# The last step of a softmax sum by an accumulating DMA, one set of denominators, and queries made later in even heads

## The chip, the cores and the metric

One core of a Trainium2 chip runs the kernel. The metric is the time of one execution in device microseconds, as the median of several runs. A profile is one further execution, recorded by the hardware profiler. The engines are TensorE (PE; its weight loads are PEld), VectorE (DVE), ScalarE (ACT), GpSimd (POOL) and SyncE (SP, which here only issues DMAs). Each runs its own program in order and meets the others through semaphores.

## The reference, cut to what matters

Two transformer layers over 2048 tokens of width 128: a gated linear attention and a mixture of eight experts, then the layer that the change is in, attention with 16 query heads and one shared head of keys and values, and at last a feed-forward.

```python
q = (x @ Wq + bq).reshape(B, S, H, DK)          # S 2048, H 16, DK 64
k = x @ Wk + bk
v = x @ Wv + bv
scores = jnp.einsum('bshd,btd->bhst', q, k) / np.sqrt(DK)
w = jax.nn.softmax(scores, axis=-1)
out = jnp.einsum('bhst,btd->bshd', w, v).reshape(B, S, H * DV)
return out @ Wo + bo
```

## The kernel before

The attention goes over the queries in 4 blocks of 512, and in each block over 16 heads: 64 passes, called heads here, in one run. In the code a head has a number `c` from 0 to 23 and a `turn`; eight heads are a group, and group ends and starts have extra work. In one head the scores of all 2048 keys for 512 queries are made transposed (keys on partitions) in eight steps `j`, each of 128 x 1024 values: two tiles of keys by 512 queries. ScalarE turns each step into exponentials in `pr[:, j]` (`exp_step`, L667).

Four strands of work run through a head, staggered over neighbours:

- The row maxima of a head are needed before its exponentials. While head c runs, TensorE makes rough products for head c + 1 in pairs 4 to 7 and for head c + 2 in pairs 0 to 3 (`max_pair`, L1420), and VectorE reduces each pair (`pair_max`, L1032). When pair 7 of head c + 1 is reduced, VectorE makes the row maximum (`row_max`, L1039), and SyncE sends it out to DRAM and back, spread over all partitions, into `minus_max` (L355, L357). ScalarE then places it in PSUM ahead of every odd step (`place_max`, L676), and TensorE adds the products to it (`scores_high`, `scores_low`); in even steps TensorE adds it by a matmul.
- The queries of heads c + 2 and c + 3 are made in every even head: TensorE `make_queries` (L1474, two matmuls), ScalarE `save_query` twice (L661), SyncE doubles the high halves to the other 64 partitions (L320), VectorE `low_query` twice (L1046), SyncE doubles the low halves (L338). 31 heads do so. VectorE's order in such a head is: `pair_max` 4, 5, `add_output`, `pair_max` 6, `low_query` twice, `pair_max` 7, `row_max`, `pair_max` 0 of head c + 2. SyncE's is: two doublings of high halves, two of low halves, then the row maximum out and back.
- The exponentials times the values: `weigh_values` (L1434), quarter 3 of head c - 1 and quarters 0 to 2 of head c. ScalarE's `save_output` (L686) and VectorE's `add_output` (L1053) take the sum of head c - 1 out of PSUM; quarter 0 of head c waits for them.
- The denominators: GpSimd adds the eight steps into `acc`, 128 x 1024, seven adds a head (`sum_probabilities`, L518), with two buffers. At the end of the next head TensorE sums `acc` over its partitions (`denominators`, `sum_columns`, L1447), 2 halves in 4 quarters each, 8 matmuls with a weight load each, listed as 16 instructions in the views. VectorE adds the result to `den`. In four heads of a group GpSimd also normalises a pair of outputs (L532).

`pr` has one buffer for each step, so ScalarE's exponential of the next head waits until the values and the sums have read the old one (L671, L672).

In head 6 of a group TensorE also projects the group before (`project_group`, L1459), and in head 7 it turns it back.

Of the kernel before, what the change touches and what calls it, by code (L numbers as in the profile page):

```python
# [5 lines left out]
ALU = mybir.AluOpType  # L6
# [11 lines left out]
HEADS = 16  # L18
# [13 lines left out]
STEPS = KT // 2  # L32
# [6 lines left out]
GROUP = 8  # L39
PAIRS = GROUP // 2  # L40
# [21 lines left out]
def build(nc, io, out):  # L62
    with ExitStack() as ctx:
# [3 lines left out]
        def sem(name):  # L67
            return ctx.enter_context(nc.semaphore(name))
# [93 lines left out]
        pr = sb("pr", [P, STEPS, 2, BT])  # L162
        acc = sb("acc", [P, 2, 2, BT])
# [12 lines left out]
        def bank(b):  # L176
# [15 lines left out]
         gt_psum, act1_ready, hid_ready, down_psum, down_added, kp_psum, khh_ready, kh_ready, kl_ready, vp_psum, v_copied, v_ready,  # L192
         bo_added, q_psum, qh_ready, ql_ready, st_ready, p_ready, pv_done, pool_acc, mx_ready, mx_free,
         rowmax_ready, max_out, o_copied, o_added, den_psum, den_added, rden_ready, rden_out,
         share_in, spread, shifted, normed, pj_psum, ot_ready, tp_psum, wo_added, b2_added, ff_psum, ff_ready,
         fo_psum, fo_added, y_out, wq_scaled, placed, keys_swapped) = (sem(n) for n in """
            w_first w_in consts pool_step dve_step xn_ready xnT_psum xnT_ready var_ready rstd_ready ab_exp
# [4 lines left out]
            down_psum down_added kp_psum khh_ready kh_ready kl_ready vp_psum v_copied v_ready bo_added q_psum qh_ready ql_ready  # L202
            st_ready p_ready pv_done pool_acc mx_ready mx_free rowmax_ready max_out o_copied o_added
            den_psum den_added rden_ready rden_out share_in spread shifted normed pj_psum ot_ready tp_psum wo_added
            b2_added ff_psum ff_ready fo_psum fo_added y_out wq_scaled placed keys_swapped""".split())
        x_in = [sem(f"x_in{b}") for b in range(NB)]
# [25 lines left out]
        NF = FF // P  # L232
        ADDS = STEPS - 1

# [11 lines left out]
        def follow(turn, c):  # L246

            return min(2, ALL - 1 - (HEADS * turn + c)) if isinstance(turn, int) else 2
# [138 lines left out]
        def _(pool):  # L387
# [130 lines left out]
            def sum_probabilities(turn, c, steps):  # L518
                for j in steps:
# [6 lines left out]
                    else:  # L526
# [3 lines left out]
                                            ALU.add).then_inc(pool_acc, 1)  # L530

            def normalise_pair(group, parity, k):  # L532

                pool.wait_ge(share_in, group * 32 + 32)
                pool.wait_ge(o_added, group * GROUP + 2 * k + 2)
                nc.gpsimd.tensor_tensor(osum[:, parity, k, :], share[:, k, :], osum[:, parity, k, :],
                                        ALU.mult).then_inc(normed, 1)
# [15 lines left out]
            def head(turn, c):  # L553
                if closing(turn) and 1 <= c % GROUP < NB:
                    rsqrt_rows(4, c % GROUP - 1)
                    shift_rows(c % GROUP - 1)
                if follow(turn, c):
                    sum_probabilities(turn, c, range(1, 4))
                    if c >= GROUP and 2 <= c % GROUP < 2 + PAIRS:
                        normalise_pair(turn * 2 + c // GROUP - 1, (c // GROUP - 1) % 2, c % GROUP - 2)  # L560
                    sum_probabilities(turn, c, range(4, ADDS + 1))
                else:
                    sum_probabilities(turn, c, range(1, SUMMED + 1))

# [8 lines left out]
        def _(act):  # L573
# [93 lines left out]
            def exp_step(turn, c, j):  # L667
                act.wait_ge(st_ready, turn * (HEADS * STEPS) + c * STEPS + j + 1)
                if c > 0:

                    act.wait_ge(pv_done, turn * (HEADS * QUADS) + (c - 1) * QUADS + j // 2 + 1)  # L671
                    act.wait_ge(pool_acc, turn * (HEADS * ADDS) + (c - 1) * ADDS + max(1, j))  # L672
                nc.scalar.activation(pr[:, j, :, :], ps[:, 2 * (j % 2):2 * (j % 2) + 2, :],  # L673
                                     ACT.Exp).then_inc(p_ready, 1)
# [29 lines left out]
            def head(turn, c):  # L704
# [4 lines left out]
                place_max(turn, c, 3)  # L709
                if c % 2 == 0 and after > 1:  # L710
                    save_query(turn, c + 2)
                    save_query(turn, c + 3)
                if c > 0:
                    save_output(turn, c - 1)
                exp_step(turn, c, 2)
                exp_step(turn, c, 3)
                place_max(turn, c, 5)
                exp_step(turn, c, 4)
                exp_step(turn, c, 5)
# [444 lines left out]
        def _(pe):  # L1164
# [289 lines left out]
            def denominators(turn, c):  # L1454

                pe.wait_ge(pool_acc, turn * (HEADS * ADDS) + (c + 1) * ADDS)
                sum_columns(c, [acc[:, c % 2, a, :] for a in range(2)])

# [21 lines left out]
            def head(turn, c):  # L1480
# [8 lines left out]
                if after:  # L1489
                    max_pair(turn, c + 1, 4)  # L1490
                if makes:
                    if c > 1:
                        pe.wait_ge(den_added, turn * HEADS + c - 1)
                    make_queries(c + 2, turn + (c + 2) // HEADS)
                if c > 0:
# [7 lines left out]
                if after:  # L1503
                    max_pair(turn, c + 1, 6)
                weigh_values(turn, c, 0)
                if after:
# [167 lines left out]
```

## Time and profile before

| | |
|---|---|
| median of 3 runs | 1701.26 us (1700.92 to 1702.48) |
| profiled execution, its own time | 1704.59 us |
| its span, first to last instruction | 1702.9 us |
| mean granted TensorE clock | 0.979 |
| attention | from near 475 to 1661 us of the span |
| busy: TensorE, VectorE, ScalarE, GpSimd | 1567.2, 1062.2, 951.5, 1277.8 us |

Busy time is a sum over the whole span, and engines overlap. What sets the time is read from the chain of waits, which is followed back from the last instruction, and, inside a head, from the timeline: the start of each instruction or group of equal ones, its time, and in square brackets how long its engine had been idle and whose work ended the idling.

### The profile page before, as it was taken

The numbers are of one execution on the slowest core, as the hardware profiler recorded it, in microseconds if no ns is written. First come the engines' busy times: TensorE is split into PE (matmuls) and PEld (weight loads), VectorE is DVE, ScalarE is ACT, GpSimd is POOL, SyncE is SP. The second block draws the span as 40 slices with busy tenths as digits, with TensorE's granted clock in tenths as the row PEclk, the third lists the DMA queues.
The fourth block names the chain that finished last, engine by engine and source line by source line (L and its number), as shares of the span: only waits on it lengthen the run. The fifth ranks groups of instructions, "written<-read, shape, count | busy, mean of one in ns | idle before, by whom it ended". The sixth has DMA issues, their size and how long they took to land.

```text
span 1702.9 us, 30316 instructions
## 1 busy us (share of the span) xinstructions
PE 1567.2 (92%) x11936; PEld 717.9 (42%) x11936; DVE 1062.2 (62%) x1582; ACT 951.5 (56%) x1149; POOL 1277.8 (75%) x668
## 2 busy tenths in 40 slices
PE   3899997999799999999999999999999999999998
PEld 2798875666333333333333333333333333333336
DVE  6996556557566666666656666665666566567622
ACT  4000103223367776766667776766766677678762
POOL 5895231211398889988988998898899889989991
PEclk8999998999599999999999999999999999999999
DMA  2101110000111121112112111211111121112110
GB/s 79 38 19 31 40 43 10 19 18 10 28 15 15 13 38 17 16 15 40 16 14 38 16 14 16 41 14 16 23 28 16 14 42 17 16 14 38 14 7 26
DMA packets 61073, 40.31 MB, mean 24 GB/s; under 512 B 28720, under 2 KB 56080, under 8 KB 60944
## 3 DMA queue, kind: packets, MB, share of 16 engines
q1 hardware_dynamic: 60512, 38.30, 13.5%
q8 instruction: 91, 1.49, 0.4%
q14 instruction: 38, 0.31, 0.1%
q10 hardware_dynamic: 432, 0.21, 0.0%
HBM read 25.19 MB, written 4.37 MB: 17 GB/s over the span
## 4 chain that ended last, share of the span: by engine, by line
PE 47%; DMA 23%; DVE 22%; ACT 4%; issue 3%; POOL 1%; SPq 0%; DVEq 0%; ACTq 0%; POOLq 0%
PE ps L1443 14%; DMA minus_max<-maxima 12%; DVE cmax L1036 12%; DMA maxima<-m 10%; PE ps L1384 5%; PE ps L1430 4%; PE ps L1306 3%; ACT ps L683 3%; DVE osum L1057 3%; PE ps L1256 2%; DVE qlow L1049 2%; PE ps L1198 2%; PE ps L1477 2%; PE ps L1463 1%; PE ps L1313 1%
## 5 line engine op out<-in xcount | busy, mean ns | idle before, releaser
L529 POOL TENSOR_TENSOR acc<-acc,pr 128x1024 f32<-128x1024 f32 x382 | 899.5, 2355 | 106.9 <-ACT pr L673 62.9
L1036 DVE TENSOR_REDUCE cmax<-ps 128x1 f32<-128x1024 f32 x512 | 626.7, 1225 | 363.5 <-PE ps L1430 359.0
L673 ACT ACTIVATE pr<-ps 128x1024 f32<-128x1024 f32 x512 | 499.7, 1020 | 215.3 <-PE ps L1406 206.2
L1443 PE MATMUL ps<-pr,vt 128*64 128x512 f32 x2048 | 495.9, 604 | 25.5 <-DVE osum L1057 25.5
L683 ACT ACTIVATE ps<-minus_max 128x1024 f32<-128x1024 f16 x256 | 263.2, 1028 | 130.5 <-DMA minus_max<-maxima 123.8
L1384 PE MATMUL ps<-qhh,khl 64*128 64x512 f16 x1024 | 306.6, 378 | 30.9 <-ACT ps L683 30.8
L1384 PE MATMUL ps<-qhh,klh 64*128 64x512 f16 x1024 | 302.5, 378 | 0.0
L1443 PEld LDWEIGHTS ps<-pr,vt 128*64 128x64 f32 x2048 | 129.6, 136 | 253.3 <-issue 174.1
L1430 PE MATMUL ps<-khh,qhh 64*128 64x512 f16 x1024 | 206.7, 398 | 17.6 <-DVE cmax L1036 17.6
L1384 PE MATMUL ps<-qlow,khl 64*128 64x512 f16 x512 | 193.0, 377 | 0.0
L1384 PE MATMUL ps<-qlow,klh 64*128 64x512 f16 x512 | 193.0, 377 | 0.0
L1430 PEld LDWEIGHTS ps<-khh,qhh 64*128 64x128 f16 x1024 | 59.6, 109 | 263.2 <-DVE cmax L1036 169.2
L529 POOL TENSOR_TENSOR acc<-pr 128x1024 f32<-128x1024 f32 x64 | 150.6, 2353 | 9.5 <-ACT pr L673 9.4
L1384 PEld LDWEIGHTS ps<-qhh,khl 64*128 64x128 f16 x1024 | 96.6, 99 | 77.1 <-ACT ps L683 49.9
L1384 PEld LDWEIGHTS ps<-qhh,klh 64*128 64x128 f16 x1024 | 96.4, 99 | 53.4 <-issue 0.6
L1406 PE MATMUL ps<-minus_max,ones 64*128 64x512 f16 x512 | 97.9, 378 | 3.7 <-DMA minus_max<-maxima 2.8
L630 ACT ACTIVATE act<-ps 128x512 f32<-128x512 f32 x64 | 38.1, 596 | 104.5 <-PE ps L1315 99.6
L481 POOL TENSOR_TENSOR ew<-ew,wscale 128x512 f32<-128x512 f32 x8 | 8.3, 1038 | 93.4 <-DMA ew<-in_ew 93.4
L473 POOL TENSOR_TENSOR amat<-amat,eye 128x256 f32<-128x256 f32 x32 | 23.2, 724 | 68.9 <-DVE amat L898 68.9
L1384 PEld LDWEIGHTS ps<-qlow,khl 64*128 64x128 f16 x512 | 48.2, 94 | 60.6 <-issue 0.6
L456 POOL TENSOR_TENSOR qprod<-ukk,qdots 128x1024 f32<-128x1024 f32 (+7 forms) x44 | 63.1, 1461 | 14.1 <-DVE qdots L872 14.1
L1306 PE MATMUL ps<-ew,hidT 128*128 128x128 f32 x512 | 66.0, 284 | 6.2 <-DVE hidT L938 4.3
(182 smaller groups left out, 1872.8 us busy)
## 6 DMA issues: line engine op xcount, KB each, us to landing
minus_max<-maxima SPq DMA_DIRECT2D x64, 128.0 KB, 4.3
share<-inverses SPq DMA_DIRECT2D x14, 512.0 KB, 6.0
qhh<-qhh SPq DMA_DIRECT2D x64, 64.0 KB, 1.9
qlow<-qlow SPq DMA_DIRECT2D x64, 64.0 KB, 1.9
scratch<-ukk SPq DMA_DIRECT2D x32, 96.0 KB, 2.0
sub<-scratch SPq DMA_DIRECT2D x64, 48.0 KB, 1.9
ew<-in_ew SPq DMA_DIRECT2D x24, 128.0 KB, 2.2
x<-in_x SPq DMA_DIRECT2D x4, 256.0 KB, 5.0
```

Source lines behind the costliest of these rows:

```text
L456: last = nc.gpsimd.tensor_tensor(qprod[:, n % QSLOTS, 0:s1 - s0, a, :].rearrange("p s (h d) -> p s h d", d=DH), ukk[:, s0:s1, a, :].rearra ...
L529: nc.gpsimd.tensor_tensor(acc[:, c % 2, :, :], first, pr[:, j, :, :], ALU.add).then_inc(pool_acc, 1)
L630: nc.scalar.activation(act1[:, n % 2, :], bank(2 * (n % 2)), ACT.Silu, scale=1.0 / WSCALE).then_inc(act1_ready, 1)
L673: nc.scalar.activation(pr[:, j, :, :], ps[:, 2 * (j % 2):2 * (j % 2) + 2, :], ACT.Exp).then_inc(p_ready, 1)
L683: nc.scalar.activation(ps[:, 2:4, :], minus_max[:, c % 2, :].unsqueeze(1).broadcast_to([P, 2, BT]), ACT.Copy, scale=MSPLIT).then_inc(place ...
L1036: V.tensor_reduce(cmax[:, c % 2, i // 2, i % 2:i % 2 + 1], ps[:, at:at + 2, :].rearrange("p b c -> p (b c)"), AX.X, ALU.max).then_inc(mx_f ...
L1057: V.tensor_tensor(own, ps[DK:2 * DK, OB, :], own, ALU.add).then_inc(o_added, 1)
L1306: last = mm(ps[:, dst, t * P:(t + 1) * P], hidT[:, b % 2, j, t * P:(t + 1) * P], ew2[:, s, j, :], start=(j == 0), stop=(j == HID // P - 1))
L1384: done = mm(bank(at + a), keys[a][half, cols], queries[half, c % RING, :], start=first, stop=last, skip_group_check=placed)
L1406: last = mm(bank(a), ones16[half, :], minus_max[half, c % 2, :], start=False, stop=True)
L1430: last = mm(bank(at + a), qhh[half, c % RING, :].rearrange("d (p t) -> d t p", t=TPB)[:, i // 2, :], khh[half, m * BT:(m + 1) * BT], start ...
L1443: last = mm(ps[DK * a:DK * (a + 1), OB, :], vt[:, t, :], pr[:, t // 2, a, :], start=(t < 2), stop=(t >= KT - 2))
```

## The change

GpSimd adds steps 0 to 6 only (`ADDS = STEPS - 2`). Step 7 is added to `acc` by a DMA that accumulates, issued by GpSimd (`add_last`). In the next head, after its first three adds, GpSimd folds the two halves of `acc` into one (`fold`), and TensorE sums one half instead of two. ScalarE's exponential of step 7 waits for the DMA instead of an add. The last head, which had and has five adds and takes the rest by TensorE, keeps both halves.

In even heads `make_queries` moves from behind max pair 4 to behind max pair 6 of head c + 1, and ScalarE's two `save_query` from ahead of `save_output` to behind placing 5. VectorE's and SyncE's programs aren't changed.

```diff
-        ADDS = STEPS - 1
+        ADDS = STEPS - 2
...
+            def add_last(turn, c):
+                pool.wait_ge(pool_acc, turn * (HEADS * ADDS) + (c + 1) * ADDS)
+                pool.wait_ge(p_ready, turn * (HEADS * STEPS) + (c + 1) * STEPS)
+                pool.dma_start(acc[:, c % 2, :, :], pr[:, STEPS - 1, :, :], accum_op=ALU.add).then_inc(last_added, 16)
+
+            def fold(turn, c):
+                pool.wait_ge(last_added, turn * (16 * HEADS) + 16 * (c + 1))
+                nc.gpsimd.tensor_tensor(acc[:, c % 2, 0, :], acc[:, c % 2, 0, :], acc[:, c % 2, 1, :],
+                                        ALU.add).then_inc(folded, 1)
...
+                sum_probabilities(turn, c, range(1, 4))
+                if c >= GROUP and 2 <= c % GROUP < 2 + PAIRS:
+                    normalise_pair(turn * 2 + c // GROUP - 1, (c // GROUP - 1) % 2, c % GROUP - 2)
+                if c > 0:
+                    fold(turn, c - 1)
                 if follow(turn, c):
-                    sum_probabilities(turn, c, range(1, 4))
-                    if c >= GROUP and 2 <= c % GROUP < 2 + PAIRS:
-                        normalise_pair(turn * 2 + c // GROUP - 1, (c // GROUP - 1) % 2, c % GROUP - 2)
                     sum_probabilities(turn, c, range(4, ADDS + 1))
+                    add_last(turn, c)
                 else:
-                    sum_probabilities(turn, c, range(1, SUMMED + 1))
+                    sum_probabilities(turn, c, range(4, SUMMED + 1))
...
-                    act.wait_ge(pool_acc, turn * (HEADS * ADDS) + (c - 1) * ADDS + max(1, j))
+                    if j <= ADDS:
+                        act.wait_ge(pool_acc, turn * (HEADS * ADDS) + (c - 1) * ADDS + max(1, j))
+                    else:
+                        act.wait_ge(last_added, turn * (16 * HEADS) + 16 * c)
...
                 place_max(turn, c, 3)
-                if c % 2 == 0 and after > 1:
-                    save_query(turn, c + 2)
-                    save_query(turn, c + 3)
                 if c > 0:
                     save_output(turn, c - 1)
                 exp_step(turn, c, 2)
                 exp_step(turn, c, 3)
                 place_max(turn, c, 5)
+                if c % 2 == 0 and after > 1:
+                    save_query(turn, c + 2)
+                    save_query(turn, c + 3)
...
-                pe.wait_ge(pool_acc, turn * (HEADS * ADDS) + (c + 1) * ADDS)
-                sum_columns(c, [acc[:, c % 2, a, :] for a in range(2)])
+                pe.wait_ge(folded, turn * HEADS + c + 1)
+                sum_columns(c, [acc[:, c % 2, 0, :]])
...
                 if after:
                     max_pair(turn, c + 1, 4)
-                if makes:
-                    if c > 1:
-                        pe.wait_ge(den_added, turn * HEADS + c - 1)
-                    make_queries(c + 2, turn + (c + 2) // HEADS)
...
                 if after:
                     max_pair(turn, c + 1, 6)
+                if makes:
+                    if c > 1:
+                        pe.wait_ge(den_added, turn * HEADS + c - 1)
+                    make_queries(c + 2, turn + (c + 2) // HEADS)
                 weigh_values(turn, c, 0)
```

## Rows read from the trace of the kernel before

**Rows 1.** The page: busy time (1) and the chain that ended last (4).
```profile
PE 1567.2 (92%) x11936; PEld 717.9 (42%) x11936; DVE 1062.2 (62%) x1582; ACT 951.5 (56%) x1149; POOL 1277.8 (75%) x668
...
PE 47%; DMA 23%; DVE 22%; ACT 4%; issue 3%; POOL 1%; SPq 0%; DVEq 0%; ACTq 0%; POOLq 0%
```

**Rows 2.** Waits, 700 to 1680 us: engine line <- releaser: us, times, longest.
```profile
ACT ps L683 <- DMA minus_max<-maxima: 89.9, 43, 3.0
...
ACT pr L673 <- POOL acc L529: 4.1, 4, 1.0
```

**Rows 3.** Chain of waits, 575 to 620 us: start, us, what.
```profile
596.95 3.30 DMA maxima<-m
...
600.27 4.19 DMA minus_max<-maxima
...
606.60 1.05 PE ps L1477 x2
...
615.96 0.17 DVE m L1044
```

**Rows 4.** Timeline of an odd head: start, us, engine, line, [idle before <- releaser].
```profile
586.72 1.03 ACT L683 ACTIVATE ps<-minus_max 128x1024 f32<-128x1024 f16 x1 [2.20 <-DMA minus_max<-maxima]
...
587.80 0.39 PE L1384 MATMUL ps<-qhh,khl 64*128 64x512 f16 x1 [0.67 <-ACT ps L683]
...
590.75 0.59 ACT L689 ACTIVATE osum<-ps 64x512 f32<-64x512 f32 x1
...
593.18 1.94 PE L1443 MATMUL ps<-pr,vt 128*64 128x512 f32 x8 [0.41 <-DVE osum L1057]
...
593.92 1.03 ACT L683 ACTIVATE ps<-minus_max 128x1024 f32<-128x1024 f16 x1
...
595.50 1.23 DVE L1036 TENSOR_REDUCE cmax<-ps 128x1 f32<-128x1024 f32 x1 [1.21 <-PE ps L1430]
...
603.02 0.64 PE L1450 MATMUL ps<-acc,onehot 128*32 128x128 f32 x16
```

**Rows 5.** Timeline of the even head that follows.
```profile
604.48 1.03 ACT L683 ACTIVATE ps<-minus_max 128x1024 f32<-128x1024 f16 x1 [2.15 <-DMA minus_max<-maxima]
...
608.45 1.38 ACT L664 ACTIVATE qhh<-ps,bq 64x512 f16<-64x512 f32 x2
...
609.14 1.18 SPq L320 DMA_DIRECT2D qhh<-qhh  x2
...
613.15 1.53 DVE L1049 SCALAR_TENSOR_TENSOR qlow<-ps,bq,qhh 64x512 f16<-64x512 f32 x2
...
614.71 1.23 DVE L1036 TENSOR_REDUCE cmax<-ps 128x1 f32<-128x1024 f32 x1
...
616.08 0.41 PE L1430 MATMUL ps<-khh,qhh 64*128 64x512 f16 x2 [0.28 <-DVE cmax L1036]
```

**Rows 6.** Timeline of GpSimd (POOL): an odd head's sums, and one normalising.
```profile
589.77 2.35 POOL L529 TENSOR_TENSOR acc<-pr 128x1024 f32<-128x1024 f32 x1
593.05 14.83 POOL L529 TENSOR_TENSOR acc<-acc,pr 128x1024 f32<-128x1024 f32 x6 [0.94 <-ACT pr L673]
...
653.80 1.28 POOL L536 TENSOR_TENSOR osum<-share,osum 128x512 f32<-128x512 f32 x1
```

**Rows 7.** DMA issues: KB each, median us from issue to landing.
```profile
share<-inverses SPq DMA_DIRECT2D x14, 512.0 KB, 6.0
qhh<-qhh SPq DMA_DIRECT2D x64, 64.0 KB, 1.9
```

**Rows 8.** Chain of waits in a head that projects a group.
```profile
1028.75 0.41 PE ps L1430 x2
...
1038.59 0.57 PE ps L1450 x16
...
1043.48 1.23 DVE cmax L1036
```

**Rows 9.** Groups of instructions, 700 to 1680 us: count, busy us, mean ns, idle.
```profile
L422 POOL TENSOR_TENSOR rstd<-var,minus_half 128x4 f32<-128x4 f32 x3 | 3.1, 1030 | 0.1
```

More of the change, by code:

```diff
@@ L192, in build @@
          gt_psum, act1_ready, hid_ready, down_psum, down_added, kp_psum, khh_ready, kh_ready, kl_ready, vp_psum, v_copied, v_ready,
-         bo_added, q_psum, qh_ready, ql_ready, st_ready, p_ready, pv_done, pool_acc, mx_ready, mx_free,
+         bo_added, q_psum, qh_ready, ql_ready, st_ready, p_ready, pv_done, pool_acc, folded, mx_ready, mx_free,
          rowmax_ready, max_out, o_copied, o_added, den_psum, den_added, rden_ready, rden_out,
          share_in, spread, shifted, normed, pj_psum, ot_ready, tp_psum, wo_added, b2_added, ff_psum, ff_ready,
-         fo_psum, fo_added, y_out, wq_scaled, placed, keys_swapped) = (sem(n) for n in """
+         fo_psum, fo_added, y_out, wq_scaled, placed, keys_swapped, last_added) = (sem(n) for n in """
             w_first w_in consts pool_step dve_step xn_ready xnT_psum xnT_ready var_ready rstd_ready ab_exp
@@ L202, in build @@
             down_psum down_added kp_psum khh_ready kh_ready kl_ready vp_psum v_copied v_ready bo_added q_psum qh_ready ql_ready
-            st_ready p_ready pv_done pool_acc mx_ready mx_free rowmax_ready max_out o_copied o_added
+            st_ready p_ready pv_done pool_acc folded mx_ready mx_free rowmax_ready max_out o_copied o_added
             den_psum den_added rden_ready rden_out share_in spread shifted normed pj_psum ot_ready tp_psum wo_added
-            b2_added ff_psum ff_ready fo_psum fo_added y_out wq_scaled placed keys_swapped""".split())
+            b2_added ff_psum ff_ready fo_psum fo_added y_out wq_scaled placed keys_swapped last_added""".split())
         x_in = [sem(f"x_in{b}") for b in range(NB)]
```

## The prediction

> **What bounds the kernel now.** I read the page first. Three engines are well filled, TensorE 92%, GpSimd 75%, VectorE 62%, so shares alone don't decide; the chain that ended last does: TensorE, DMA and VectorE have it, GpSimd 1% [rows 1]. So I read the waits of the attention: ScalarE waits 89.9 us, in 43 heads of some 52, for the transfer `minus_max<-maxima`, and 4.1 us in all for GpSimd's sums [rows 2]. GpSimd is busy but late for nobody.
>
> The chain in order of time then shows one loop per head. The row maxima of the next head leave by DMA (3.30 us) and come back spread over the partitions (4.19 us) [rows 3]; with the reduction ahead of them some 7.7 us. When they land ScalarE places them, TensorE can go on, and it and VectorE work through to the next head's last maximum. I count each head from that placing, "t": 586.72 for an odd head, 604.48 for the even one after it [rows 4, 5]. The odd head lasts 17.76 us. The even one has its row maximum at t+11.48 (615.96 [rows 3]), so with 7.7 us it lasts 19.2; the mean is 18.5. What counts is when the row maximum starts. In the even head two query matmuls of 1.05 us lie in this chain [rows 3], and two query saves of ScalarE lie ahead of its save of the output.
>
> **The queries.** Up to TensorE's max pair 6 the changed even head runs as the odd head does now: it has the same work in the same order. So I read the odd head's times off [rows 4]: output saved at t+4.03, the matmul on the values at t+6.46 after a hole of 0.41 us, placing 5 from t+7.20 to t+8.23, last maximum at t+8.78. Against this the even head of now saves the output at t+5.37 (608.45 and 1.38 us more) and has its last maximum at t+10.23 [rows 5]. If nothing else held it, 1.4 us would be won.
>
> But something does. VectorE's program isn't changed: `low_query` twice (L1049), then `pair_max` 7, then `row_max`, and `low_query` needs ScalarE's save of the query, which now comes after placing 5. The save starts at t+8.17 (it overlaps the end of placing by 0.06, as now). Its result can be used 0.69 us later, which is how long after the save's start SyncE takes it up now (608.45, 609.14 [rows 5]); with 0.03 of handover, VectorE starts its low halves at t+8.89. From there to the last maximum it is 1.56 us now (613.15 to 614.71 [rows 5]), so t+10.45, where it is t+10.23 today. Row maximum: 0.22 us later than before. The matmuls don't matter in it: 1.05 us less 0.41 of the hole make the values' matmul 0.7 us later than in an odd head, and its max pair is ready near t+9.4, ahead of VectorE. Behind VectorE in turn waits TensorE's next max pair, at t+11.60 now (616.08 [rows 5]), t+11.82 then, and the row maxima's two DMAs. SyncE's four doublings of queries are still issued ahead of those: the last low half is done near t+10.4 and its issue, 0.59 us as each of the two at 609.14, ends by t+11.1, before the row maximum at t+11.70.
>
> 31 heads make queries. Six of them also project a group, below. 25 x 0.22 = +5.5 us.
>
> **The denominators.** Half of their matmuls go: 16 instructions take 0.57 us of the chain [rows 8], so 8 should take 0.285. In an ordinary head they lie in the shadow of the row maxima's DMAs, and nothing is gained. In the six heads that project and make queries, TensorE sets the chain from 1028.75 to 1043.48, with the sums in it [rows 8]; there the loss of 0.22 meets a gain of 0.285: -0.06 each, -0.4. In the last two heads TensorE is again what runs through: two sums, -0.6. Were the halves no cheaper at all, these terms would be +1.3 and 0.
>
> **GpSimd and the DMA.** One add of seven goes, 14.83 us for six, 2.47 each [rows 6]. In come a fold of half the size and a DMA issue. Fold: 1.24 us from the product of the same shape (1.28 busy) [rows 6]. Issue: no DMA is issued by GpSimd here. Below, 0.59 us, SyncE's own price (1.18 for two [rows 5]); above, 2.47, a whole add. I take 1.03, GpSimd's price of an operation on four elements a partition [rows 9], as an issue has no data to stream. Sum: 6 x 2.47 + 1.24 + 1.03 = 17.1 us a head, 18.3 with a normalised pair, against 18.5: covered. At 2.47 four of eight heads would be 1.2 over and the other four as good as even, up to 5 us late by the end of a group, made up again in its last heads.
>
> Landing of 512 KB that are read, added and written: below, 1.9 us as for 64 KB; the same size lands in 6.0 [rows 7]; above, twice its part beyond 1.9, since the sums are read too: 1.9 + 2 x 4.1 = 10.1. I take 6.0, the row of the same size. Who waits: the fold of this head, which stands behind three adds of the next. First add at t+3.05; the second waits for an exponential until t+6.33, so the third ends near t+11.2 [rows 6]. Issued by t+2.9, the transfer has 8.3 us, and it is done well before the row maxima's transfers start, so it doesn't meet them. After the fold: three adds. GpSimd's round with a late transfer is 1.24 + 7.41 + issue + landing, and it passes the 18.5 of the head where issue and landing together pass 9.9. With 7.0 it doesn't. The fold ends by t+12.5, t+13.7 with a pair; the denominators that now wait for it come at t+16.3 in the shorter head (603.02 [rows 4]): 2.6 us to spare. ScalarE's last exponential waits for the transfer too, after t+13.
>
> The Trainium skill, "DMA: Bandwidth & Descriptors", section on the anatomy of a DMA on the gpsimd path, gives a transfer as 2.0 us and its bytes by 436 GB/s; as an estimate from it these 512 KB would take 3.2 us, 4.4 with the bytes counted twice. By the row or by the page the sum above is the same, and by the page the first rival below would fall away; no row shows an accumulating transfer.
>
> **Sum.** 5.5 - 0.4 - 0.6 = +4.5 us. The profiled execution took 1704.59 us (span 1702.9 and 1.7 around it), so 1709.1; it is 3.3 above the median of the runs, 1701.26, and on that the forecast is 1706. A measurement of this kernel tells about 0.2%, 3.4 us, from no change, so this is barely told.
>
> **Rivals.**
> *The accumulating DMA closes GpSimd's round.* With 10.1 us to land and 1.03 to issue the round is 19.8: 1.3 us more in each of some 62 heads, +80, near 1781. With 2.47 to issue, 21.2, near 1869. For it: the doubled bytes, and a path that the trace has no row of. Against: it decides only from 9.9 us on, five times the 64 KB row. Issue and landing of 10.2 to 10.6 together give +20 to +40. Chance 0.13.
> *Faster: TensorE was the end of each head.* The even and the odd head would then gain the halved sums, 62 x 0.285 = 18 us, less the 5.5: 1689. For it: 92% busy, and half of the chain. Against: at the start of a head it idles 0.67 us for ScalarE's placing, which itself waited 2.15 to 2.20 us for the DMA [rows 4, 5]. It decides only where those sums end less than 0.3 us before what TensorE waits for. Chance 0.10.
> *Faster: the low queries don't hold the last maximum.* If the save came before placing 5 took ScalarE, VectorE could start them after its sixth maximum, at t+7.6, and the last maximum at t+9.15: 1.1 us less, 25 times, -27, near 1674. ScalarE's order is against it. Chance 0.06.
> *No change.* The 0.22 is a difference of 10.45 and 10.23, and the handovers in it are read from other places; with 0.1 left, +1.5 us, 1703. The same if the maxima's transfers land 0.1 us sooner on average, beside a queue whose doublings now come later. Chance 0.26, with the low end of the forecast.
> *Forecast as worked out*, above +3.4 us: 0.45.
>
> Its own range is 1704.7 to 1712, the upper end for 5 us of delays in places that I took as covered (a late transfer in groups, an issue of 2.47). The range of 8 in 10 goes from the first faster case to past this: 1689 to 1716; left out are the DMA case and the fastest one. Faster by over 0.2%: 0.16. Within: 0.26. Slower: 0.58, the DMA case and the forecast.
>
> **What would show it.** In the changed trace's even head: ScalarE's query saves at t+8.2, low queries at t+8.9, last maximum at t+10.45, VectorE idle about 1.3 us ahead of the low queries; output saved at t+4.0. Denominators 8 instructions in 0.3 us. GpSimd: fold 1.2 us without a wait ahead of it; a wait there for the DMA shows the first rival, and its issue shows as a gap or an operation. Odd heads stay at 17.8 us. The prediction is wrong if the way from row maximum to placing isn't 7.7 us any more, if the issue takes GpSimd over 2.5 us, or if the low halves aren't what VectorE waits for.

## The result, and the profile after

The changed kernel takes 1728.63 us (median of 8 runs, 1721.84 to 1731.93), the kernel before 1701.09 us beside it (8 runs, 1699.58 to 1706.19). The ratio is 1.0153 [1.0134, 1.0171]: 1.5% slower. The forecast was 1706 us with a range up to 1716. It named the direction, and missed most of the size: +4.9 us foretold, +27.5 measured. The profiled execution took 1729.43 us (span 1727.7) at a mean granted clock of 0.972; before it was 0.979.

The page of the changed kernel: busy time, the chain that ended last by engine, the fold's group, GpSimd's queue (packets, MB, share of the engines), and the DMA issues (count, size, us to landing).

```profile
PE 1562.9 (90%) x11432; PEld 702.0 (41%) x11432; DVE 1062.6 (62%) x1582; ACT 951.4 (55%) x1149; POOL 1263.5 (73%) x731
...
q0 software_dynamic: 9072, 33.03, 10.1%
...
PE 44%; DMA 25%; DVE 17%; ACT 8%; issue 5%; POOL 1%; SPq 0%; DVEq 0%; ACTq 0%; POOLq 0%
...
L541 POOL TENSOR_TENSOR acc<-acc 128x512 f32<-128x512 f32 x63 | 80.0, 1270 | 0.0
...
acc<-pr POOLq DMA_DIRECT2D x63, 512.0 KB, 4.6
...
share<-inverses SPq DMA_DIRECT2D x14, 512.0 KB, 6.7
```

GpSimd is 14 us less busy, its fold of 1.27 us waits for nothing (0.0 idle ahead of it), and the new transfer lands in 4.6 us. TensorE does less as well. Yet DMA has 25% of the chain instead of 23%, and the spread of the reciprocals takes 6.7 us to land where it took 6.0 [rows 7].

Then one head, as the prediction asks. This is the timeline of a changed even head, whose placing starts at t = 602.04 (start, us, engine, line, [idle before <- releaser]); [rows 5] has its like of before.

```profile
602.04 1.03 ACT L701 ACTIVATE ps<-minus_max 128x1024 f32<-128x1024 f16 x1 [1.92 <-DMA minus_max<-maxima]
...
604.52 0.88 POOL L537 DMA_DIRECT2D acc<-pr  x1 [0.30 <-POOL acc L529]
...
606.09 0.59 ACT L707 ACTIVATE osum<-ps 64x512 f32<-64x512 f32 x1
...
610.20 1.38 ACT L679 ACTIVATE qhh<-ps,bq 64x512 f16<-64x512 f32 x2
...
610.90 1.53 DVE L1067 SCALAR_TENSOR_TENSOR qlow<-ps,bq,qhh 64x512 f16<-64x512 f32 x2 [1.29 <-ACT qhh L679]
...
612.46 1.23 DVE L1054 TENSOR_REDUCE cmax<-ps 128x1 f32<-128x1024 f32 x1
...
613.72 0.16 DVE L1062 TENSOR_REDUCE m<-cmax 128x4 f16<-128x8 f32 x1
...
619.98 0.43 PE L1468 MATMUL ps<-acc,onehot 128*32 128x128 f32 x8
```

Output saved at t+4.05, query saves at t+8.16, low queries at t+8.86 after 1.29 us idle, last maximum at t+10.42, row maximum at t+11.68: each within 0.03 us of its forecast. So the ordinary heads don't hold the loss. I measured the time between one row maximum and the next through the attention, 61 intervals in each trace (the first two heads apart). Together they are 26.8 us longer. Seven of them hold 24.7 us of that, one at the start of each group but the first: they were 19.56 us on average and are 23.09. The other 54 differ by 2.1 us in all.

In those seven, two things are longer. From the row maximum to the placing it takes 9.51 us on average, where it took 8.07: 7 x 1.44 = 10.1 us. And from the placing to the next row maximum 13.58, where it took 11.48: 14.7 us, of which the queries' 0.20 a head is 1.4. The other ways are as they were: 7.76 us before and 7.74 after in ordinary heads, 9.3 in both in the six that project.

**The way.** SyncE's DMA issues at the start of a group: before,

```profile
625.36 1.34 SPq L327 DMA_DIRECT2D inverses<-rden  x4
627.63 1.31 SPq L331 DMA_DIRECT2D share<-inverses  x2
633.84 0.36 SPq L355 DMA_DIRECT2D maxima<-m  x1
637.57 0.35 SPq L357 DMA_DIRECT2D minus_max<-maxima  x1
```

and after, with GpSimd's own issue from the same timeline ahead of them (the four of L327 start with the second head's placing):

```profile
622.06 0.88 POOL L537 DMA_DIRECT2D acc<-pr  x1 [0.30 <-POOL acc L529]
...
622.90 2.85 SPq L327 DMA_DIRECT2D inverses<-rden  x4
627.25 1.31 SPq L331 DMA_DIRECT2D share<-inverses  x2
632.30 0.36 SPq L355 DMA_DIRECT2D maxima<-m  x1
636.60 0.35 SPq L357 DMA_DIRECT2D minus_max<-maxima  x1
```

L327 writes the reciprocals to memory in four small transfers, and L331 reads them back spread, twice 512 KB. L331 waits for all of L327. Where the accumulating transfer has been issued 0.84 us ahead, the four writes take 2.85 us of SyncE instead of 1.34, and the spread starts 4.35 us after the first of them instead of 2.27. The row maxima's transfer now starts 5.05 us behind the spread's issue, where it had 6.21; the spread takes 6.7 to land. So the row maxima move while it is still moving: 4.30 us from L355 to L357, where it was 3.73. In the seven places the spread goes on for 2.4 to 4.5 us after L355 now, and from L355 to L357 it takes 4.3 to 5.8. Before, the spread went on for 0.7 to 1.4 us in six places, with 3.6 to 4.0 from L355 to L357; in the seventh it went on for 4.5 us, with 4.7.

**TensorE's clock.** The head behind that way, the timeline of the changed kernel and the windows around it (us, busy by engine, then granted clock, DMA share, GB/s):

```profile
641.35 1.03 ACT L701 ACTIVATE ps<-minus_max 128x1024 f32<-128x1024 f16 x1 [3.67 <-DMA minus_max<-maxima]
...
641.38 0.39 PE L1424 MATMUL ps<-minus_max,ones 64*128 64x512 f16 x2 [1.60 <-DMA minus_max<-maxima]
...
642.43 0.39 PE L1402 MATMUL ps<-qhh,khl 64*128 64x512 f16 x1 [0.67 <-ACT ps L701]
...
643.40 3.49 PE L1461 MATMUL ps<-pr,vt 128*64 128x512 f32 x8
```
```profile
640.00:644.00 4.00, 1.95 (x12) 0.62 (x14) 0.88 (x2) 2.65 (x3) 2.66 (x2) 0.96 0.22 50
644.00:648.00 4.00, 4.00 (x18) 1.02 (x16) 1.38 (x2) 1.94 (x3) 2.34 (x1) 0.62 0.53 99
```

TensorE idled 1.60 us for the row maxima and 0.67 us for their placing; in the 4 us before 644 it was busy for 1.95. Then the granted clock is 0.62 over 4 us, so it spent most of them at 1.2 GHz, and the matmuls on the values take 3.49 us where they take 1.94 elsewhere. Six of the seven heads show this (13.09 to 14.58 us to the row maximum), one doesn't (11.69). In the kernel before no stretch of 4 us in the attention is below full clock.

### The profile page after: what moved, and what is told of

Read it like the earlier page. It is cut to its first block, busy times and chain, and to the rows that moved or that the text cites. A ratio compares the mean times of both kernels' runs of the same rounds, so it can differ in the third digit from the quotient of the medians.

```text
span 1727.7 us, 29371 instructions
## 1 busy us (share of the span) xinstructions
PE 1562.9 (90%) x11432; PEld 702.0 (41%) x11432; DVE 1062.6 (62%) x1582; ACT 951.4 (55%) x1149; POOL 1263.5 (73%) x731
## 3 DMA queue, kind: packets, MB, share of 16 engines
q0 software_dynamic: 9072, 33.03, 10.1%
## 4 chain that ended last, share of the span: by engine, by line
PE 44%; DMA 25%; DVE 17%; ACT 8%; issue 5%; POOL 1%; SPq 0%; DVEq 0%; ACTq 0%; POOLq 0%
DMA minus_max<-maxima 14%; PE ps L1461 13%; DMA maxima<-m 11%; DVE cmax L1054 7%; PE ps L1402 6%; PE ps L1448 4%; ACT ps L701 3%; PE ps L1324 3%; DVE qlow L1067 3%; PE ps L1274 2%; PE ps L1216 2%; ACT pr L691 2%; PE ps L1481 1%; DVE osum L1075 1%; ACT qhh L679 1%
## 5 line engine op out<-in xcount | busy, mean ns | idle before, releaser
L1054 DVE TENSOR_REDUCE cmax<-ps 128x1 f32<-128x1024 f32 x512 | 626.7, 1225 | 364.7 <-PE ps L1448 360.3
L529 POOL TENSOR_TENSOR acc<-acc,pr 128x1024 f32<-128x1024 f32 x319 | 750.7, 2353 | 92.2 <-ACT pr L691 63.2
L1461 PE MATMUL ps<-pr,vt 128*64 128x512 f32 x2048 | 504.2, 613 | 13.3 <-DVE osum L1075 13.3
L529 POOL TENSOR_TENSOR acc<-pr 128x1024 f32<-128x1024 f32 x64 | 157.2, 2456 | 47.2 <-ACT pr L691 47.0
L541 POOL TENSOR_TENSOR acc<-acc 128x512 f32<-128x512 f32 x63 | 80.0, 1270 | 0.0
L1067 DVE SCALAR_TENSOR_TENSOR qlow<-ps,bq,qhh 64x512 f16<-64x512 f32 x64 | 47.8, 747 | 41.4 <-ACT qhh L679 40.4
```

The lines of the kernel that those rows point to most:

```text
L529: nc.gpsimd.tensor_tensor(acc[:, c % 2, :, :], first, pr[:, j, :, :], ALU.add).then_inc(pool_acc, 1)
L541: nc.gpsimd.tensor_tensor(acc[:, c % 2, 0, :], acc[:, c % 2, 0, :], acc[:, c % 2, 1, :], ALU.add).then_inc(folded, 1)
L1054: V.tensor_reduce(cmax[:, c % 2, i // 2, i % 2:i % 2 + 1], ps[:, at:at + 2, :].rearrange("p b c -> p (b c)"), AX.X, ALU.max).then_inc(mx_f ...
L1067: V.scalar_tensor_tensor(qlow[0:DK, c % RING, :], ps[head_rows(c), SM, :], bq[:, c % HEADS:c % HEADS + 1], qhh[0:DK, c % RING, :], ALU.add ...
L1461: last = mm(ps[DK * a:DK * (a + 1), OB, :], vt[:, t, :], pr[:, t // 2, a, :], start=(t < 2), stop=(t >= KT - 2))
```

## The experiments

The theory after this: in seven places a chain of three links costs 25 us. (1) GpSimd's transfer is in flight when the reciprocals are written, and holds the small writes. (2) So the spread comes late and meets the row maxima. (3) TensorE idles longer and its clock falls. The rivals: the queries alone or the sums alone make the loss; the clock falls for another reason; GpSimd's issue, not the bytes of its transfer, is what disturbs. The runs below cut the chain at link (1) and at link (3). Link (2) is read from the traces alone. All runs are compared with the kernel before on their own chip (median there 1680 to 1685 us), and a difference to it is worked out from the ratio. The changed kernel ran there again as the yardstick, without an edit:

> The changed kernel itself, for its time and its trace on the same chip as the runs beside it. All theories: 1.2 to 1.8% over before, group starts with a late placing and a lower clock as in its first profile.

It took 1706.88 us against 1683.93, ratio 1.0139 [1.0123, 1.0155]: +23.4 us.

What the traces show at the seven places stands in one table. "Lead" is from the first write L327 to GpSimd's issue (negative: the issue is ahead), "spread" from L327 to L331, "gap" from L331 to the row maxima's L355, all medians of seven; "way" is from row maximum to placing, "head" from placing to the next row maximum, both means.

```
kernel               lead     spread  gap    way    head   ratio [95%]
before               none     2.24    6.34   8.07   11.48
changed              -0.85    4.34    4.73   9.51   13.58  1.0153 [1.0134, 1.0171]
changed, again       -0.83    4.35    4.03   9.40   12.56  1.0139 [1.0123, 1.0155]
queries alone        none     2.23    5.98   7.94   11.68  1.0051 [1.0033, 1.0069]
sums alone           +0.42    2.25    6.39   8.46   11.71  1.0022 [1.0009, 1.0036]
add, last of group   +0.10    4.23    4.11   9.17   12.51  1.0150 [1.0124, 1.0175]
add, first of group  none     2.24    6.16   7.54   11.75  1.0043 [1.0023, 1.0062]
filler, third head   -0.84    4.32    4.24   9.23   11.69  1.0107 [1.0092, 1.0122]
16 KB transfer       -0.84    2.24    6.00   7.59   11.76  1.0046 [1.0032, 1.0060]
```

**The two halves of the change.** First the queries moved alone, GpSimd's sums as before:

```diff
                 place_max(turn, c, 5)
+                if c % 2 == 0 and after > 1:
+                    save_query(turn, c + 2)
+                    save_query(turn, c + 3)
...
                     max_pair(turn, c + 1, 6)
+                if makes:
...
+                    make_queries(c + 2, turn + (c + 2) // HEADS)
```

> Only the queries moved; GpSimd's seven adds and both halves of the sums as before. Theory A (the accumulating DMA ahead of a group's start delays the reciprocals' transfers, these the row maxima's, TensorE then idles and its clock falls): no extra loss at group starts, the row maximum of ordinary even heads at t+11.68 instead of t+11.48, so about 25 x 0.2 = 5 us above before, near 1706, no slice of the attention at a lower clock. Rival B (the moved queries leave TensorE idle and bring the clock down by themselves): 13 us or more above before, near 1715 or later, with the clock low at group starts.

Then the sums alone (`ADDS`, `add_last`, `fold`, `denominators`), the queries where they were:

```diff
-        ADDS = STEPS - 1
+        ADDS = STEPS - 2
...
+                    add_last(turn, c)
```

> Only the sums changed (six adds, accumulating DMA, fold, one half of denominators); queries where they were. Theory A: the way from row maximum to placing at the seven group starts stays at 9.2 to 10.2 us instead of 8.1 (+10 us in all), and if TensorE's idling alone brings the clock down, another +13: 1711 to 1724. Rival B: near 1701, the clock full. If it is 1711 with a full clock, the clock's part needs both halves of the change.

Measured: queries 1692.14 against 1685.04, 1.0051 [1.0033, 1.0069], +8.6 us; sums 1689.21, 1.0022 [1.0009, 1.0036], +3.7 us. Together they cost 23.4, so some 11 us come only when both are made. The timeline of the sums alone shows why, at a place where the changed kernel holds the writes:

```profile
921.65 1.29 SPq L327 DMA_DIRECT2D inverses<-rden  x4
922.07 0.88 POOL L537 DMA_DIRECT2D acc<-pr  x1 [0.30 <-POOL acc L529]
923.90 1.77 SPq L331 DMA_DIRECT2D share<-inverses  x2
```

GpSimd's issue comes 0.42 us behind the first write and not 0.84 ahead of it. The writes take 1.29 us, as before, and the spread follows in 2.25; so it is at five of the seven places, and at the other two it follows 0.7 and 0.9 us later than in the kernel before. The way is a little longer (8.46, +0.4). Moving the queries changes the order of the two issues by 1.3 us, and with it the whole chain.

**The wrong head.** This was to take the transfer away from where it disturbs: for one head in each group GpSimd adds step 7 itself, with a seventh add.

```diff
+        def by_dma(g):
+            return g % GROUP != GROUP - 1
```

> The whole change, but step 7 of the last head of each group (seven of 63) is added by GpSimd instead of the DMA, so that no accumulating transfer is under way when the reciprocals are spread. Theory A: way from row maximum to placing at group starts back near 8.1 us, clock full, about 24 us less than the changed kernel: near 1704. Rival (the accumulating transfers cost everywhere, by sharing the DMA engines with every row maximum): 7 of 63 undone, at most 3 us less, near 1725. Rival C (fold and later denominators make the group's start late): no difference, 1728.

Sent with it, filler products for TensorE at a group's start, 12 matmuls into a bank that the real ones then write over, so that it doesn't idle:

```diff
+                if j == 0 and c >= GROUP and c % GROUP == 0:
+                    pe.wait_ge(low_doubled[c % 2], turn * (8 * HEADS) + 16 * (c // 2 + 1))
+                    for again in range(2):
+                        half_products(0, c, j, k_high, qhh, first=True)
+                        half_products(0, c, j, k_low, qhh)
+                        half_products(0, c, j, k_high, qlow, last=True)
                 half_products(0, c, j, k_high, qhh, first=True)
```

> The whole change, and at each group's start TensorE makes the first step's products two more times (12 more matmuls, 1.3 us) while it waits for the row maxima; the output is the same. If idling before the placing is what brings TensorE's clock down, the clock stays full and 13 us come back of the 1728, less what the filler delays where the wait is shorter (at most 7 x 0.7 = 5): 1715 to 1720. The late transfers (+10) stay. If the clock falls for another reason, 1728 or up to 5 more.

Both missed. The add took 1707.42 us, 1.0150 [1.0124, 1.0175], and the filler 1718.82 us, 1.0209 [1.0185, 1.0233]. I had taken the wrong heads: GpSimd's issue ahead of the writes belongs to a group's first head (the writes start in its second), not to the last one of the group before, and the long wait of TensorE is in the third. The first of the two still says something. In it the lead is between -0.1 and +0.2 us, and though SyncE issues the writes in 1.29 us, the spread comes 3.4 to 5.4 us after the first of them: between the two orders above lies a steep step, within half a microsecond. The second says that 12 matmuls in a head that doesn't idle cost their time (the interval in which they lie is 20.11 us, 18.95 in the changed kernel), and keep no clock elsewhere: it still fell in four of the seven third heads.

**The right head.** The same two edits, at `g % GROUP == 0` (but the very first) and at `c % GROUP == 2`:

```diff
+        def by_dma(g):
+            return g == 0 or g % GROUP != 0
```
```diff
-                if j == 0 and c >= GROUP and c % GROUP == 0:
+                if j == 0 and c >= GROUP and c % GROUP == 2:
```

> The run that theory A needed in place of e3: there the DMA of the group's last head was taken away, but by the traces the reciprocals are spread one head later, at the start of a group's second head, and the accumulating DMA beside them is that of its first head. Here step 7 of the first head of each group (seven of 63) is added by GpSimd. Theory A: way from row maximum to placing ahead of a group's third head back to 7.2 to 8.6 us as with the queries alone, clock full, so 16 to 24 us less than the changed kernel. Rival, the accumulating transfers cost everywhere: at most 3 us less. Rival, fold and late denominators: no difference.

> The whole change, and in each group's third head, where the placing is late (e5 had it in the first head), TensorE makes the first step's products twice more while it waits. If its idling is what brings the clock down, the clock stays at full there and 8 to 13 us come back, the late transfers (+10) staying. If the clock falls for another reason: the same time as the changed kernel or up to 5 us more.

The add in place of the transfer: 1692.16 us, 1.0043 [1.0023, 1.0062], +7.2 us. SyncE's issues in that trace (the helper lies eight lines lower):

```profile
926.48 1.30 SPq L335 DMA_DIRECT2D inverses<-rden  x4
928.72 1.29 SPq L339 DMA_DIRECT2D share<-inverses  x2
```

The writes and the spread are as before, the way is 7.54 us, and TensorE has its full clock in all seven heads (one other dip, at 626 us). Seven transfers of 63 gone take back some 16 of the 23 us; what is left is of the size of the queries alone. That is links (1) to (3) undone by their first.

The filler: 1700.34 us, 1.0107 [1.0092, 1.0122], by the medians 6.5 us faster than the changed kernel and by the ratios 5.4, though it has 12 matmuls more in seven heads. Here is one of those heads in the changed kernel, on the same chip, timeline and windows,

```profile
791.75 0.39 PE L1424 MATMUL ps<-minus_max,ones 64*128 64x512 f16 x2 [3.07 <-DMA minus_max<-maxima]
...
794.63 2.83 PE L1461 MATMUL ps<-pr,vt 128*64 128x512 f32 x6
```
```profile
788.00:792.00 4.00, 0.93 (x10) 0.19 (x4) 1.28 (x2) 0.27 (x1) 3.44 (x3) 1.00 0.61 33
792.00:796.00 4.00, 3.33 (x14) 0.97 (x14) 1.23 (x1) 3.35 (x4) 0.58 (x1) 0.51 0.69 131
```

and the same head with the filler:

```profile
787.06 1.03 ACT L701 ACTIVATE ps<-minus_max 128x1024 f32<-128x1024 f16 x1 [3.83 <-DMA minus_max<-maxima]
...
787.08 0.39 PE L1430 MATMUL ps<-minus_max,ones 64*128 64x512 f16 x2 [0.46 <-DMA minus_max<-maxima]
...
789.11 1.94 PE L1467 MATMUL ps<-pr,vt 128*64 128x512 f32 x8
```
```profile
784.00:788.00 4.00, 3.01 (x30) 1.09 (x30) 1.52 (x2) 0.94 (x1) 3.56 (x3) 1.00 0.23 33
788.00:792.00 4.00, 3.86 (x26) 1.34 (x28) 1.79 (x2) 3.65 (x5) 2.37 (x2) 1.00 0.69 132
```

The transfer is as late (ScalarE waits 3.83 us for it), the ways stay long (9.23), but TensorE idles 0.46 us instead of 3.07, the granted clock stays 1.00, and the row maximum is at 11.68 to 11.73 us in all seven. On this chip the clock's part was (12.56 - 11.68) x 7 = 6.2 us, and 5.4 to 6.5 came back. Link (3) is shown, and it is a link of its own: it can be cut without the first.

How long TensorE idles doesn't decide alone. In the two traces of the changed kernel the clock fell in 9 of the 14 places, after 1.47 to 3.07 us of idle ahead of the placing, and stayed at full in 5, after 0.73 to 2.22. With the filler the idle was 0.76 us at most in the seven.

The Trainium skill, "TensorE: Matmul & The Clock Gate", section on how the clock oscillates in real kernels, tells of a kernel whose TensorE waits for a DMA after each short stretch of work and is throttled again at every one. These rows agree that such a wait can bring the clock down, but here it did so in 9 places of 14.

**Bytes or issue.** The transfer of a group's first head is issued as before, but adds 32 columns of 1024 (16 KB); the other 992 columns of step 7 are left out of that head's sums.

```diff
+                if g and g % GROUP == 0:
+                    sums, last = acc[:, c % 2, 0, 0:32], pr[:, STEPS - 1, 0, 0:32]
```

> The whole change, but the accumulating DMA of each group's first head adds only 32 of the 1024 columns, 16 KB instead of 512 KB; the other 992 columns of step 7 are left out of the sums there. Issue, waits and fold stay. If it is the transfer's bytes in the DMA engines that hold up the reciprocals' writes and spread: L327 to L331 back to 2.2 us from 4.3, group starts as in e6, near 0.4% over before. If it is GpSimd's issuing: L327 stays at 2.7 us for its four and the time at 1.4% over.

1687.91 us, 1.0046 [1.0032, 1.0060], +7.7 us, as with the add. The DMA issues and SyncE's timeline:

```profile
acc<-pr POOLq DMA_DIRECT2D x56, 512.0 KB, 4.5
...
acc<-pr POOLq DMA_DIRECT2D x7, 16.0 KB, 2.1
```
```profile
918.49 1.29 SPq L327 DMA_DIRECT2D inverses<-rden  x4
920.73 1.29 SPq L331 DMA_DIRECT2D share<-inverses  x2
```

GpSimd's issue still stands 0.84 us ahead of the writes, and nothing is held: 1.29 and 2.24 us. So it is the bytes in flight, not the issue.

The traces also hold the single packets. The transfer is 128 packets of 4 KB, the four writes are 32 of 512 B, with 32 of 4 B beside them. Here are the changed kernel's packets at its first place (the writes are issued from 622.90), by queue (q0 is GpSimd's, q1 SyncE's; packets, MB, share of the 16 engines): from 623.4 to 626.1 us,

```profile
q0 software_dynamic: 128, 0.52, 102.8%
q1 hardware_dynamic: 16, 0.00, 1.2%
```

and from 626.1 to 627.2:

```profile
q1 hardware_dynamic: 48, 0.01, 5.8%
```

In all seven places the first write's packets start 1.6 to 2.0 us behind its issue, where they start after 0.76 with the queries alone, and those of the other three start only from 3.25 us on, when the last 4 KB packets are ending (near 3.5). The transfer's first packet moves 1.45 us behind GpSimd's issue. With the sums alone, where GpSimd issues 0.42 us behind the first write, it therefore moves at 1.87 us, and at the five places where the spread is in time the last write's packets have all started by 1.83. That is the step: it depends on whose packets come first. At the two other places eight or nine hadn't started, and there the spread is late.

The Trainium skill, "DMA: Bandwidth & Descriptors", section on queues, rings and completion order, says that a DMA engine serves the queues that have work in turn and drains a whole packet of one before it switches. A 4 KB packet took 0.34 us here, so by that alone a write would be held by one packet and not by the transfer; the writes' packets start 1.2 us later than with the queries alone for the first write and 1.5 to 2.2 for the others. Where the rule and the measurement differ the measurement decides, and why the hold is longer stays open.

**What the queries could have given.** The prediction's third rival priced the low queries, behind which VectorE's last maximum waits. The next kernel takes them out of the way: on top of the right head's add, `low_query` goes behind `row_max` on VectorE, and its doublings behind `place_max` on SyncE.

```diff
-                if c % 2 == 0 and after > 1:
-                    low_query(turn, c + 2)
-                    low_query(turn, c + 3)
                 if after:
                     pair_max(turn, c + 1, 7)
                     row_max(turn, c + 1)
+                if c % 2 == 0 and after > 1:
+                    low_query(turn, c + 2)
+                    low_query(turn, c + 3)
```

> e6 and, in even heads, VectorE's two low queries behind the last maximum and the row maximum, SyncE's two low doublings behind the row maximum's round trip. If the low queries are what holds the row maximum at t+11.68, it starts near t+10.7, 1.0 us earlier in 25 heads: about 25 us less than e6, 1 to 1.5% faster than before. If instead TensorE or GpSimd follows closely (GpSimd's sums need 18.3 us in heads that normalise), 0 to 10 us less.

1674.73 us against 1683.93, 0.9955 [0.9938, 0.9971]: faster than with the add alone by 17.4 us by the medians and by 14.8 by the ratios. An even head with t = 561.10:

```profile
569.27 1.38 ACT L693 ACTIVATE qhh<-ps,bq 64x512 f16<-64x512 f32 x2
...
570.47 1.22 DVE L1068 TENSOR_REDUCE cmax<-ps 128x1 f32<-128x1024 f32 x1 [1.79 <-PE ps L1462]
...
571.73 0.16 DVE L1076 TENSOR_REDUCE m<-cmax 128x4 f16<-128x8 f32 x1
...
571.81 1.52 DVE L1081 SCALAR_TENSOR_TENSOR qlow<-ps,bq,qhh 64x512 f16<-64x512 f32 x2
```

The row maximum is at t+10.63 instead of 11.68, and 25 x 1.05 = 26 us. But a projecting head went from 20.31 to 21.51 us, 6 x 1.2 = 7: there the next head's matmuls wait for low queries that are now late. The odd heads' intervals are 0.3 us longer too (17.83 against 17.50), which the expectation had not. From the first row maximum to the last the trace is 15.4 us shorter than that with the add alone.

With that order, GpSimd's sums of before (seven adds, no transfer, no fold, two halves):

```diff
-        ADDS = STEPS - 2
+        ADDS = STEPS - 1
```

> Queries moved and low queries late as in e8, but GpSimd's seven adds and no DMA or fold, as before the change. If GpSimd's relief by the DMA is worth something once the loop is faster: GpSimd needs 17.3 us a head, 18.5 where it normalises, against a loop of some 18.0, so up to 0.5 us in 28 heads, 5 to 14 us slower than e8: ratio to before 0.999 to 1.004. If not: as e8, 0.9955, or better for want of the DMAs.

1672.86 against 1680.18, 0.9950 [0.9935, 0.9966]: the same. ScalarE's waits have 7.2 us for GpSimd in all:

```profile
ACT pr L674 <- POOL acc L530: 7.2, 7, 1.0
```

So the fold, the transfer and the halved denominators buy nothing measurable even with heads that are 0.3 to 0.4 us shorter on average, projecting ones apart.

Two more, to win the projecting heads back: the low queries early in the six projecting heads and three others of the last group, late everywhere else, with the transfer and with seven adds.

```diff
+        def early(turn, c):
+            return c >= GROUP and c % GROUP == 6 or closing(turn) and 2 <= c % GROUP <= NB
```

> e8, but in the six heads that project and the three in the last turn that transpose, where TensorE waits for the low queries before it may reuse their bank, these stay ahead of the last maximum. There e8's interval between row maxima was 21.51 us against 20.31: 1.2 us back in each of nine heads, 9 to 11 us less than e8, ratio 0.989 to 0.990.

```diff
-        ADDS = STEPS - 2
+        ADDS = STEPS - 1
```

> e11's order of the low queries with GpSimd's seven adds and no DMA or fold (e9 with the nine heads as in e11). If the changed sums are worth nothing, as e9 against e8 said, this is e9's 0.9950 less 1.2 us in nine heads, 0.989 to 0.990, at or below e11's 0.9929. If GpSimd becomes the limit, 0.993 or above.

1669.80 against 1680.18, 0.9929 [0.9917, 0.9942], and 1672.12 against 1682.85, 0.9937 [0.9915, 0.9959]. Both came out above what was expected of them. The second shows where it went: the projecting head lost its 1.2 us, but the one ahead of it took them up (17.87 + 21.73 = 39.60 us for the two, on average of six, with all low queries late, 19.01 + 20.53 = 39.54 here). That TensorE's work sets the length of the two together would explain it; no run tests that. The first is the fastest kernel of this study, 0.7% below the kernel before, but its interval meets those of the other three.

## Why the prediction was wrong

**What bounds the kernel: right.** The row maxima's transfers are what ScalarE waits for at the start of each head, and GpSimd's relief brought nothing measurable, in the changed kernel or with shorter heads.

**Queries: right in ordinary heads.** Row maximum 0.20 us later, foretold 0.22; every time of the even head within 0.03 us. The queries alone cost +8.6 us [5.6, 11.6], foretold +5.5, which lies just under the low end of the interval; where the other 3 us went is not shown.

**Denominators: about right.** Eight matmuls show 0.43 us where sixteen show 0.64 [rows 4]: 0.21 less, taken 0.285. A projecting head is 0.22 us shorter (20.53 to 20.31), taken 0.06: another -1 us. The loss of 0.22 that was set against the gain there did not come: with the queries alone a projecting head takes 20.52 us, with the sums alone 20.31.

**GpSimd and landing: right where it was sized.** Fold 1.27 us (1.24), issue 0.88 and 0.30 of idle ahead of it (1.03), landing 4.6 (6.0, bounds 1.9 and 10.1). The estimate that the prediction worked out from the Trainium skill, "DMA: Bandwidth & Descriptors", section on the anatomy of a DMA on the gpsimd path, 4.4 us with the bytes counted twice, was nearer to the landing than the row of the same size. The first rival needed 9.9 us for issue and landing together and didn't come. TensorE as the end of each head didn't either: the halved sums gained nothing in the ordinary heads.

**The step that failed** is "it is done well before the row maxima's transfers start, so it doesn't meet them". The first half of it holds: issued at 622.06 and landed near 627, the transfer is long done at 632.30. But I held it against one transfer only. Once in a group SyncE has six others between the two, the four writes of the reciprocals and the spread's two, and it met those: 622.06 and 4.6 us is 626.7, and the spread, which waits for the writes, is issued at 627.25. They handed the delay on: 2.1 us at the spread, 1.4 us at the placing, and that seven times is 10 us. The prediction never looked at a head in which a group's reciprocals go out; the rows that it read are from ordinary and projecting heads.

**The term that was not there** is TensorE's clock, 13 us in the profiled execution. The trace of before gave no dip in the attention to read it from; what the rows did show was that TensorE idles at each head's start, and that a placing that has waited 2.2 us stands ahead of that [rows 4, 5]: any delay of the transfer falls to TensorE as idling, and the sum had no term for what idling does to it. 5.5 - 0.4 - 0.6, with 10 and 13 and 1 less in the projecting heads, makes 26.5; the runs show 27.5. The clock's part is also the least steady: in the trace from the other chip it was 6 us.

The prediction said what would make it wrong: "the way from row maximum to placing isn't 7.7 us any more". That was the sign, in 7 of 61 heads. As a mean over all of them it would hardly have shown: 7.94 us before, 8.09 after.

**Open.** Why the clock fell in six of the seven places in the first profile and in three in the other chip's, where the ways were about as long (9.51 and 9.40 us); with the sums alone it fell once, after a way of 9.30, and with the wrong head's add in three. Why the small writes' packets wait for nearly the whole transfer is not shown; no run had a transfer between 16 and 512 KB, or the writes on another queue. Nor did any run cut link (2), the spread beside the row maxima, by itself.

## What to carry to other kernels

Before a large transfer is put where it "has time", list every small transfer on every queue that runs in that time, in the rare stages too (here once in eight heads), and what waits for the last of them; a mean head shows none of it. Where the chain already waits for a DMA at each turn, ask what TensorE's clock does if that wait grows by a microsecond or two: here that doubled the loss in one trace. And if two edits are each nearly free, their sum needn't be: one may move an issue by a microsecond to the wrong side of another's.

## What the runs showed of the hardware

- An accumulating DMA issued by GpSimd, 512 KB in 32-bit numbers within the on-chip memory, takes 0.88 us of GpSimd to issue and 4.6 us to land in the changed kernel (4.8 with the sums alone), as medians; with 16 KB it lands in 2.1 us. Its first packet moves 1.45 us behind the issue.
- Four writes of 4 KB, issued by SyncE 0.84 us behind such a 512 KB transfer, take 2.7 to 2.9 us of SyncE instead of 1.3, and what waits for them starts 2.1 us later. Issued 0.42 us ahead of it they are held at two places of seven (by 0.7 and 0.9 us), and 0.84 us behind 16 KB not at all. What tells is whether their 512 B packets start ahead of the transfer's first 4 KB packet; in the changed kernel, where none do, they start 1.6 to 3.9 us behind the first write's issue instead of 0.8 to 1.9 (one place 2.2).
- After 1.47 to 3.07 us of idle TensorE and up to 0.67 more, the granted clock fell to 0.5 to 0.6 of full over some 4 us in 9 of 14 places, and in one of them eight matmuls of 128x512 took 3.49 us instead of 1.94; in the other 5 it stayed at 1.00, after 0.73 to 2.22 us. With twelve matmuls put into that idling it stayed at 1.00 in all seven, and the kernel was 5.4 to 6.5 us faster with more work in it.
